# Patch embedding in two halves and the token layers as a pipeline of jobs over four steps, in an early-fusion kernel

### Which function is being tuned?

```python
patches = im.reshape(b, c, hp, P, wp, P)                 # 8 x 8 patches: 256 tokens an image
x = jnp.einsum('bchpwq,dcpq->bhwd', patches, conv_w)     # 2048 -> 128 for each token
x = x.reshape(b, hp * wp, -1) + conv_b
for i in range(2):                                       # two layers
    y = _ln(x, ln1_g[i], ln1_b[i])
    q, k, v = split(y @ qkv_w[i])                        # 8 heads of 64
    q = softmax(q, axis=-1) * scale                      # over the 64 numbers of a head
    k = softmax(k, axis=-2)                              # over the 256 tokens
    ctx = einsum('bhnd,bhne->bhde', k, v)
    att = einsum('bhnd,bhde->bhne', q, ctx)
    x = x + att @ out_w[i] + out_b[i]
    y = _ln(x, ln2_g[i], ln2_b[i])
    x = x + gelu(y @ ff1_w[i] + ff1_b[i]) @ ff2_w[i] + ff2_b[i]
return _ln(x, lnf_g, lnf_b) @ head_w + head_b            # 128 -> 192
```

### What was edited?

The patches lie in two halves of 512 tokens, each in its own part of the buffer, and only the first half is loaded and multiplied ahead of everything. The rows in SBUF and in memory that a transfer moves are 2 KB now. The 16 products of the second half go to bank 7, which `claim` leaves out meanwhile. They are issued in four parts: one product behind the first half, five behind the turning of the first two images, one inside step 0 and nine at the end of step 0. SP loads the second half in four pieces of 1 MB, with layer 0's `wqkv` (own semaphore `ld_qkv`) behind the first, and `row` behind them.

The token layers become eight jobs (layer and image). `step` runs from 0 to 11. In a step, the job `now` does norm 1's transposes, queries, keys and values; `last` (one step older) the transposes of keys and queries, context, output; `second` the hidden layer; `third` the second dense layer with the next norm; `fourth`, in layer 1 only, the final norm's transposes and heads with the statistics and norm of 192 numbers. As there are four images, layer 1's first job starts in step 4, one step after layer 0's second dense layer of the same image. The pieces of the jobs are woven by hand on each engine. The statistics have columns of their own (`TT` on) and `LN_TURN` numbers the norms. Keys, hidden values and context weights are laid out per image. The norm for the 96-row stage goes to `z`, not `y96`, image by image, and the transposes of image b + 1 are put ahead of the products of image b.

```diff
+HALF_PARTS = [(k, k + 4) for k in range(0, 16, 4)]
+JOBS = L * B
-        patches = big[:, :].rearrange("p (k t) -> p k t", k=KC)
+        patches = [big[:, 8192 * i:8192 * i + 8192].rearrange("p (k t) -> p k t", k=KC) for i in range(2)]
...
             def claim(key, reader, last=None):
+                if turn[0] % 8 in set_aside:
+                    turn[0] += 1
...
+            second_half(0, 1)
+            pe.wait_ge(consts_ready, 1)
+            turn_patches(0)
+            turn_patches(1)
+            second_half(1, 6)
...
+            for step in range(JOBS + 4):
+                now, last, second, third, fourth = jobs_at(step, 0, 1, 2, 3, 4)
+                if now: turn_tokens(2 * now[0], now[1])
+                if last: token_values(last[0], 2 * last[1] + 1)
+                if third: second_tokens(*third)
+                if last: turn_keys(*last)
+                if step == 0: second_half(6, 7)
+                elif step == 1: turn_patches(2); turn_patches(3)
+                if now: token_queries(now[0], 2 * now[1])
+                if fourth and fourth[0] == L - 1: turn_tokens(2 * L, fourth[1])
+                if now: token_values(now[0], 2 * now[1])
+                if last: token_context(*last)
+                if second: turn_tokens(2 * second[0] + 1, second[1])
+                if now: token_queries(now[0], 2 * now[1] + 1)
+                if fourth and fourth[0] == L - 1: token_heads(fourth[1])
+                if last: turn_queries(*last)
+                if second: hidden_tokens(*second, 0)
+                if last: context_weights(*last)
+                if second: hidden_tokens(*second, 1)
+                if now: token_keys(*now)
+                if step == 0: second_half(7, KC)
+                if last: token_outputs(*last)
...
             pe.wait_ge(fused_consts, 1)
-            turn96(5)
             pe.wait_ge(ld_fused, LD_FUSED)
-            qkv96(5, wqkv96[0])
+            turn_first(0)
+            for b in range(B):
+                if b < B - 1:
+                    turn_first(b + 1)
+                qkv96(5, wqkv96[0], [b])
```

More of the change, by code:

```diff
@@ L36 @@
 TT = B * NT
+JOBS = L * B
+LN_TURN = {(0, b): b + 1 for b in range(B)}
+for step in range(1, JOBS + 4):
+    for back, n in ((3, 2), (4, 0), (1, 1)):
+        l, b = divmod(step - back, B)
+        if 0 <= step - back < JOBS and (n or l == L - 1):
+            LN_TURN[2 * l + n if n else 5, b] = len(LN_TURN) + 1
 H = 12
@@ L438, in turn_tokens @@
[L438 to L472, removed]
@@ new lines, in _, with second_half @@
+                mm = pe.matmul(ps[:, :], convw[:, k, :], patches[0][:, k, :], start=(k == 0), stop=(k == KC - 1))
+            done(mm, "act")
+            def second_half(k0, k1):
+                for k in range(k0, k1):
+                    if k in ld_half:
+                        pe.wait_ge(ld_half[k], 16)
+                    mm = pe.matmul(bank[7][:, :], convw[:, k, :], patches[1][:, k, :],
+                                   start=(k == 0), stop=(k == KC - 1))
+                if k1 == KC:
+                    mm.then_inc(conv_made, 1)
+                    holder[7] = ("conv", 1)
+                    set_aside.clear()
@@ L476, in _ @@
                     done(mm, "act")
[L478 to L483, removed]
-                            mm = pe.matmul(ps[:, 128 * c:128 * c + 128], v_v[:, t, 128 * c:128 * c + 128],
-                                           expk[:, t, 128 * c:128 * c + 128], start=(i == 0), stop=(i == 1))
-                    done(mm, "dve")
@@ L534, in _, with context_weights @@
-            turn_tokens(2 * L)
-            pe.wait_ge(ld_head, 16 * (1 + B))
-            for b in range(B):
+            def context_weights(l, b):
+                pe.wait_ge(dve_evac, free_at[("ctx", l, b)])
+                pe.wait_ge(ld_layer[l], 48)
+                ps = claim(("g", l, b), "dve")
+                for c in range(NC4):
+                    mm = pe.matmul(ps[:, 128 * c:128 * c + 128], ctxT[:, b, c, :], wout[l][:, c, :],
+                                   start=True, stop=True)
+                done(mm, "dve")
@@ new lines, in token_outputs @@
+            def token_outputs(l, b):
+                pe.wait_ge(dve_evac, free_at[("g", l, b)])
+                ps = claim(("o", l, b), "dve")
+                for i in range(2):
+                    t = 2 * b + i
+                    pe.wait_ge(act_evac, free_at[("qT", l, t)])
+                    for c in range(NC4):
+                        mm = pe.matmul(ps[:, 128 * i:128 * i + 128], qT_v[:, c, 128 * t:128 * t + 128],
+                                       gmat[:, b, c, :], start=(c == 0), stop=(c == NC4 - 1))
+                done(mm, "dve")
@@ L1002, in _ @@
[L1002 to L1020 removed]
+            act.wait_ge(ld_vec, 16)
@@ L1839, in _ @@
                 .then_inc(fused_consts, 1)
-            for b in range(B):
-                power(B * 5 + b, range(NT * b, NT * b + NT), CP)
             pool.wait_ge(ld_fused, LD_FUSED)
```

516 lines of the change are left out of this document (334 added, 182 removed).

### What did one profiled run look like?

One profiled execution on the slowest core, in us unless ns is written; L12 is line 12 of the kernel. 1 busy time (PEld: TensorE's weight loads), 2 busy tenths in 40 slices (PEclk: granted clock), 3 DMA queues, 4 the chain that ended last, 5 costly groups with the idle time before them and its releaser, 6 DMA issues.

```text
span 1013.8 us, 21092 instructions
## 1 busy us (share of the span) xinstructions
PE 933.2 (92%) x7346; PEld 744.0 (73%) x7347; DVE 525.4 (52%) x1676; ACT 424.9 (42%) x1148; POOL 258.5 (25%) x392
## 2 busy tenths in 40 slices
PE   7699799869999999999799999987999998988996
PEld 3359668747888888888576666574899985775996
DVE  0386576584444644546426666567344337466333
ACT  0253464422554454545116666520445542431552
POOL 1100100151332332322023333210454422012431
PEclk9898998979999999999989999986999999988998
DMA  9800000020000000000000000039111119033113
GB/s 351 274 1 1 1 0 1 1 95 0 2 2 2 2 2 2 2 2 2 2 1 1 2 1 2 2 79 281 39 46 43 41 49 225 10 120 130 43 40 86
DMA packets 28060, 50.27 MB, mean 50 GB/s; under 512 B 4476, under 2 KB 21804, under 8 KB 27084
## 3 DMA queue, kind: packets, MB, share of 16 engines
q1 hardware_dynamic: 23756, 40.55, 13.6%
q0 software_dynamic: 4224, 8.66, 2.7%
HBM read 41.13 MB, written 8.06 MB: 49 GB/s over the span
## 4 chain that ended last, share of the span: by engine, by line
PE 81%; DVE 14%; issue 2%; ACT 1%; DMA 1%; POOL 0%; ACTq 0%; DVEq 0%; SPq 0%; POOLq 0%
PE bank L599 12%; PE bank L851 9%; PE bank L608 7%; PE bank L682 6%; PE bank L814 6%; PE bank L617 4%; PE bank L692 3%; PE bank L567 3%; PE bank L824 3%; PE bank L424 3%; PE bank L708 2%; PE bank L415 2%; DVE st L1231 2%; PE bank L458 2%; PE bank L484 2%
## 5 line engine op out<-in xcount | busy, mean ns | idle before, releaser
L599 PE MATMUL bank<-low,qg 96*120 96x288 f32 x464 | 133.4, 410 | 0.5 <-DVE low L1352 0.5
L1819 POOL TENSOR_TENSOR rstd<-ve,mhalf 96x3 f32<-96x3 f32 (+1 forms) x44 | 35.2, 800 | 303.4 <-DVE ve L1237 303.4
L1855 POOL TENSOR_TENSOR qg<-low,wlT 96x240 f32<-96x240 f32 x116 | 68.8, 595 | 161.3 <-PE bank L599 143.7
L1397 DVE TENSOR_REDUCE nm<-bank 120x1 f32<-120x288 f32 x116 | 53.1, 458 | 109.7 <-PE bank L599 108.2
L1065 ACT ACTIVATE pt<-bank,nm 120x288 f32<-120x288 f32 x116 | 58.1, 501 | 108.4 <-DVE nm L1397 107.9
L608 PEld LDWEIGHTS bank<-wms,pt 121*96 121x96 f32 x696 | 84.9, 162 | 16.6 <-issue 0.6
L608 PE MATMUL bank<-wms,pt 121*96 121x120 f32 x696 | 90.1, 265 | 0.4 <-ACT big L1076 0.4
L599 PEld LDWEIGHTS bank<-low,qg 96*120 96x120 f32 x464 | 76.6, 183 | 18.0 <-issue 2.1
L851 PE MATMUL bank<-low,big 128*128 x504 | 87.7, 329 | 0.9 <-ACT big L1151 0.9
L851 PEld LDWEIGHTS bank<-low,big 128*128 128x128 f32 x504 | 81.6, 189 | 4.4 <-issue 4.4
L682 PE MATMUL bank<-low,qg 96*126 96x288 f32 x224 | 75.8, 421 | 0.9 <-DVE low L1352 0.9
(11 more groups left out here) (246 smaller groups left out, 1702.6 us busy)
## 6 DMA issues: line engine op xcount, KB each, us to landing
low<-in_ew SPq DMA_DIRECT2D x16, 579.0 KB, 7.3
big<-in_patches SPq DMA_DIRECT2D x7, 1024.0 KB, 13.2
big<-in_ew SPq DMA_DIRECT2D x4, 1152.0 KB, 13.5
big<-in_ew SPq DMA_DIRECT2D x4, 768.0 KB, 20.4
tokens<-y SPq DMA_DIRECT2D x3, 864.0 KB, 17.9
z<-results SPq DMA_DIRECT2D x8, 216.0 KB, 4.0
low<-in_qkv_w SPq DMA_DIRECT2D x2, 768.0 KB, 10.8
big<-in_ew SPq DMA_DIRECT2D x4, 384.0 KB, 11.8
```

The lines of the kernel that those rows point to most:

```text
L599: mm = pe.matmul(bank[v % 3][0:MR, 0:N], qg[v % 4][0:r, k, :], kT[0:r, k, N * b:N * b + N], start=(k == 0), stop=(k == CK - 1))
L1397: dve.tensor_reduce(nm[v % 4][0:MR, :], bank[v % 3][0:MR, 0:N], AX.X, ALU.max, negate=True)\
L1855: pool.tensor_tensor(qg[u][0:CP, :, :].rearrange("p k (h n) -> p k h n", h=H), qT[0:CP, :, n0:n0 + RT].unsqueeze(2).to_broadcast([CP, CK, ...
```

### What were the times without the change?

| | us |
|---|---|
| median of three runs | 1015.14 (1014.59 to 1017.35) |
| profiled execution | 1015.7 |
| its span | 1013.8 |
| TensorE busy in it | 933.2 |
| VectorE busy | 525.4 |
| ScalarE busy | 424.9 |
| GpSimd busy | 258.5 |

### What was expected?

TensorE, busy 92%, bound the kernel, except in the token part, where three engines took turns and gaps lowered its clock. The 96-row stage starting at 185.6 instead of 219.4 saved 33.8 us: 981.4 forecast, range 966 to 1001.

### Did it help?

Run time went down by 3.4%.

The median of four runs is 980.09 us (979.54 to 984.95), against 1014.92 (1014.59 to 1017.35) for the kernel before in the same session: a ratio of 0.966 (95% interval 0.963 to 0.970), 34.8 us less. The profiled execution took 979.99 us with a span of 978.1. The prediction was 981.4.

A forecast was written before the change was run, and what follows sets the result against it.

The forecast's parts named there:

- Start: Kernel start: first matmul at 4.7 us (bounds 4.0 and 5.34), 16 products of the first half end at 20.6.
- Second half, copy and first norm: Behind the first half: product, table load, copy, transposes, five products to 27.6, plus 1.0 for lower clock: 28.6.
- Steps 0 to 2: Pipeline filling: first step to 41.7, second to 54.5 with 0.8 added for VectorE, third to 68.0.
- Steps 3 to 7: Full pipeline, all four jobs: 15.3 us a step without waits, to 144.6; bounds 0 and 1.5 a step.
- Step 8: Pipeline without a new job, one head: 12.0 us plus 0.7 waiting for the weights, to 157.3.
- Drain: Last token work, latencies uncovered: 24.3 us plus 4.0 for lower clock, including a 4.7 constants wait, to 185.6.
- Stage: The 96-row stage: reordered but the same work, 28.7 us (bounds 26 and 30).
- Behind it nothing changes: All code after the 96-row stage: no change, so the sum saved is 33.8 us.
- Rival 1: Token pipeline: VectorE sets the step, 1.5 us a step slip, 12 more, 993 (988 to 1003); chance 0.20.
- Rival 2: Patch loading: transfers at 228 GB/s, 10 us more, 991; chance 0.08.
- Rival 3: Token pipeline: small waits hold TensorE at 1.2 GHz; all of it 1108, half 1045; chance 0.05.
- Rival 4: Token pipeline: overlap does not arise, queue waits chain steps of about 20.5 us, 1012 to 1018; chance 0.05.

The follow-up runs named there:

- 1: Kernel after with all 16 products of the second half issued and copied right behind the first half: 988.31 us.
- 2: Kernel after with Gelu in the token layers replaced by Identity, so no table loads in the pipeline: 980.24 us.
- 3: Kernel after with one unused VectorE addition of 128x512 put into each of steps 1 to 8: 979.01 us.
- 4: Kernel after with three unused VectorE additions of 128x512 put into each of steps 1 to 8: 989.24 us.
- 6: Kernel after with TensorE's wait for GpSimd's constants moved behind the products for queries, keys and values: 980.03 us.
- 7: Kernel after with TensorE's constants wait moved behind the query, key and value products, and most constants made early: 971.12 us, ratio 0.956.
- 9: Kernel after with VectorE applying the last token norm ahead of image 2's heads in the drain: 979.84 us.
- 8: Kernel after with GpSimd's four transfers of zeros issued behind the first two powers instead of at the start: 978.67 us.
- 11: Kernel after with constants early and their wait moved, zeros late, and last token norm ahead of the heads: 967.31 us, ratio 0.953.
- 5: Kernel before with unread identity products filling TensorE's gaps, order of work untouched: 1002.56 us, ratio 0.989.
- 10: Kernel after with the first four steps of the contraction loaded in pieces of their own: 980.62 us.
- 12: As 11, plus the first four contraction steps in pieces of their own and three identity products in the drain: 967.36 us, ratio 0.952.

### Why was the prediction right, and where it was not?

The mechanism held and the time was 1.3 us off, but this came from terms with errors of either sign. By its steps:

1. **Start: the step that failed.** The first half was to end at 20.6 and ended at 23.8. The first product started even earlier than assumed (4.08, not 4.7). Two terms were too small. The early pieces arrive more slowly than TensorE takes them: two waits, 1.25 us together, where I had compared only the total of 5 MB at 389 GB/s with its deadline. From 4 to 6.5 us only 169 GB/s moved, from 6.5 to 9.5 us 373. And the slow pace at the start was taken over from the kernel before as 2.2 us. After, the first two products take 2.08 us each, where a product at full pace takes 0.86, and the next 28 records 14.3 instead of 12.0: 4.7 us. The length of these 28 records is not steady: 13.54 to 15.26 us in eight executions with the start as it is (the kernel after and experiments 1 to 4, 6, 7 and 9), 13.87 and 12.47 in 8 and 11. The two shortest waits ahead of them (0.42 and 0.45 us) go with the two quickest (12.47 and 13.54), but one of 0.69 goes with 14.26 in 4 and with 15.26 in 7. The column of the granted clock says 1.00 through it, so the rows don't show what sets this pace, and it stays open.
2. **Second half, copy and first norm.** 1.0 us was added for a lower clock and there was none: the five products took 4.29 us, as predicted. Step 0 started at 30.92, 2.3 late instead of 3.2.
3. **Steps 0 to 2.** Starts at 30.92, 44.09, 56.89 and 70.43, so 13.2, 12.8 and 13.5, against 13.1, 12.8 and 13.5. The wait for the context copies in step 1 was 0.5, not 0.8.
4. **Steps 3 to 7.** 15.33 each against 15.3, without a wait. This was the heart of the sum, and experiments 2 to 4 bear it out: table loads hidden, 1.3 us of room for VectorE. The Trainium skill, "ScalarE: Activation LUTs", section "What ACT_TABLE_LOAD costs", has a drain of some 1.4 us on top of each load; by it the sum was 993. The trace disagrees: Gelu ended, a load of 1.28 us began 0.01 us later, and the exponential began 1.30 us after the load's start (84.24 to 85.54).
5. **Step 8.** TensorE waits 0.5 us for ScalarE's key copies, and its weight load (PEld) 0.4 for the context weights, together near the 0.7 predicted, though not the same wait. The step lasts 13.3 us instead of 12.7.
6. **Drain.** From the end of step 8 to the stage 24.3 + 4.0 were predicted, and it took 26.1, 2.2 less. (The pieces listed there add up to 24.2 as they stand, so no overlap was taken off.) The last heads' statistics and power with the constants, 3.0 + 4.7, measured 7.58 us as one wait. What the step did not see is that GpSimd's filling stretches VectorE's norm of image 3, and that the first 96-row transposes need neither that norm nor the constants. Only experiments 6 and 7 showed the worth of this at the scores, counted from the first token transposes: moved, 4.0 us; made early, 6.7.
7. **Stage.** 28.2 us to the scores instead of 28.7; the kernel before's own, counted in the same way, is 29.1.

The start's and the drain's errors, +2.5 at the start of step 8 and -1.6 from there to the stage, nearly cancel (the stage starts 0.9 late), and that is luck. "Behind it nothing changes" held for the code and missed 1.6 us that the clock gave.

**The rivals.** Rival 1 (VectorE sets the step) did not arise, but it was near: three additions brought it about. Rival 2 (transfers at 228 GB/s): from 18 to 24 us, packets mostly of 2 KB moved 394 GB/s. Rival 3: the clock was 1.00 for 76.7 us; the Trainium skill's "TensorE: Matmul & The Clock Gate", section "A second HAM failure mode: psum-queue depth-cycling", tells of a clock that swings as a kernel cycles through PSUM banks. This trace shows no such swing in a rotation of eight banks, and experiment 4 none with a wait of 0.5 us in each step. Rival 4 would have shown steps of 20.5.

### What carries over to other kernels?

Sum each engine's time over one job first: a pipeline over jobs got the largest sum (TensorE's 15.3 us) to within 0.1 us, and the distance to the next (VectorE's 14.0, waits and gaps included) is what could still be added. Where a pipeline drains, look for work that has no part in its data (constants, masks) and stands behind its last step: here this was worth more at the scores than any other single edit of the kernel after, and in full only when it was done for all engines that wait for it. Of an edit in a chain with a later wait, expect nothing until that wait is gone.

### What did the runs show of the hardware?

**Two engines, one port.** VectorE's small operation on 96x128 numbers (L1527) takes 5.01 us beside GpSimd's addition of 5.06 us, and the norm of image 3 takes 3.70 beside two memsets, 1.18 without them. In the kernel before, the same operation runs just ahead of the addition and takes 0.21 us. The two behind it, 0.36 us together when they run alone (L1530 in the kernel after), take 5.18. An addition that reads a PSUM bank is not held beside a memset of 2.01 us (207.05):

```profile
207.07 0.35 DVE L1333 TENSOR_TENSOR h<-bank,row 96x192 f32<-96x192 f32 x1 [1.42 <-PE bank L542]
...
221.84 0.21 DVE L1371 TENSOR_SCALAR lanes<-consts 96x128 bf16<-96x128 f32 x1
221.97 5.18 DVE L1374 TENSOR_SCALAR spare_row<-spare_row,vec 128x26 f32<-128x26 f32 x2
222.06 5.06 POOL L1846 TENSOR_TENSOR h<-h,row 96x2304 f32<-96x2304 f32 x1 [2.42 <-DVE y L1247]
```

This fits one engine being held until the other's instruction ends, for some kinds of instruction and not for all. The Trainium skill, "SBUF — State Buffer", section "SBUF: two separate sides", says that GpSimd and VectorE, in some of its modes, share a pair of ports that one instruction holds to its end; this trace agrees, by 5.01 against 0.21.

**Two stretches whose clock differs from kernel to kernel, in unchanged code.** The first lies at the end of the first attention. In the kernel after, the clock from 452 to 462 us is 0.66; in 7 the same pieces, 5.6 us earlier, run at 1.00, and the timeline has the same gaps ahead of them (0.39, 0.50, 0.98 and 0.58 us). The products of L706 take 2.42 and 3.23 us instead of 1.75 each and those of L740 1.78 instead of 1.22: 2.7 us. The clock there is 1.00 in the kernel before and in 2, 5, 6, 7 and 11, and 0.57 to 0.72 in the kernel after and in 1, 3, 4, 8, 9, 10 and 12. The second lies ahead of the second attention: 0.79 from 500 to 516 us in the kernel before and in 6, some 3 us, and 1.00 in the kernel after and in 5. Busy time by stretch of 2 (the first stretch) and of 6 (the second):

```profile
453.80:463.80 10.00, 7.70 (x231) 6.36 (x229) 2.38 (x9) 0.49 (x1) 0.00 (x0) 1.00 0.02 3
```

```profile
463.90:479.90 16.00, 14.54 (x61) 9.69 (x60) 7.77 (x27) 4.80 (x10) 7.86 (x7) 0.79 0.01 1
```

So an edit can gain or lose some 3 us far behind its place. It does not go by how early the pieces come: at the scores 2 is 1.8 us later than the kernel after, 6 and 7 are 2.9 and 5.6 earlier, and all three gain the 2.7 us, while 3, at 1.5 earlier, does not. What decides it is open. A result of a few microseconds should be read at the landmark behind the edit as well as at the end.
